# Deformable sampling from corner differences, tap sums on TensorE, and whole-image shifts in layer 3

## The edit

In layer 2, VectorE forms the differences of the padded image along x, along y and along both, once per image. TensorE transposes image and differences, and ScalarE evicts them in 9 blocks of 128 rows; the table row holds value, y difference, x difference and mixed difference, the table is 34 cells wide, and 9 contiguous DMAs write it. A sample takes two VectorE instructions (384 and then 192 elements wide) instead of one of ScalarE and three of VectorE. TensorE adds the nine weighted taps by accumulating products with the identity in PSUM; GpSimd only gathers. In layer 3, a shift DMA carries a whole image (1,156 elements a partition instead of 612), 64 DMAs an image instead of 128, into two buffers instead of three. The second stream has 166 steps an image instead of 161, and `PACE` is another string.

```diff
-PW = 37
+PW = 34
...
     def dve(self, dve, b):   # layer 2
-        yield from skip(6)
-        pp, fl, gt, om, ix, ii = self.pp, self.fl, self.gt, self.om, self.ix, self.ii[b % 2]
+        yield
+        pad = self.pad[0:96]
+        dve.wait_ge(*S("pad_act", b, 1))
+        dve.tensor_tensor(self.dx, pad[:, :, 1:1187], pad[:, :, 0:1186], AL.subtract).then_inc(*S.mark("slope", b, "x"))
+        dve.tensor_tensor(self.dy, pad[:, :, 34:1186], pad[:, :, 0:1152], AL.subtract).then_inc(*S.mark("slope", b, "y"))
+        dve.wait_ge(*S("slope", b, "x"))
+        dve.tensor_tensor(self.dxy, self.dx[:, :, 34:1186], self.dx[:, :, 0:1152], AL.subtract).then_inc(*S.mark("slope", b, "xy"))
+        yield
+        yield from skip(3)
+        pp, fl, gt, ix, ii = self.pp, self.fl, self.gt, self.ix, self.ii[b % 2]
...
-        dve.tensor_scalar(om, pp, -1.0, 1.0, AL.mult, AL.add).then_inc(*S.mark("index", b, "om"))
-        dve.wait_ge(*S("index", b, "om"))
-        for n, (p, q) in enumerate(((om, om), (om, pp), (pp, om), (pp, pp))):
-            i = dve.tensor_tensor(self.w4[:, n, :], p[:, 0, :], q[:, 1, :], AL.mult)
-        i.then_inc(*S.mark("index", b, "w"))
-        yield
-        yield from skip(3)
-        dve.wait_ge(*S("index", b, "w"))
...
+        def along_x(n):
+            gb = self.g[n % 6]
+            dve.wait_ge(*S(f"gather{n % 6}", b, n))
+            dve.scalar_tensor_tensor(gb[:, 0:384], gb[:, 384:768], pp[:, 1, n:n + 1], gb[:, 0:384], AL.mult, AL.add).then_inc(*S.mark("corner_x", b, n))
+
+        def along_y(n):
+            gb = self.g[n % 6]
+            dve.wait_ge(*S("corner_x", b, n))
+            dve.wait_ge(*S("back_pe", b, n // 9 - 2))
+            dve.scalar_tensor_tensor(self.tk[n // 9 % 2][:, n % 9, :], gb[:, 192:384], pp[:, 0, n:n + 1], gb[:, 0:192], AL.mult, AL.add).then_inc(*S.mark("corner_dve", b, n))
+
         for c in range(8):
-            tk = self.tk[c % 2]
             for k in range(9):
                 n = 9 * c + k
-                gb = self.g[n % 6]
-                dve.wait_ge(*S("corner_act", b, n))
-                dve.wait_ge(*S(f"gather{n % 6}", b, n))
-                for q in range(1, 4):
-                    if q > 1:
-                        dve.wait_ge(*S("chain2", b, n, q - 1))
-                    i = dve.scalar_tensor_tensor(tk[:, k, :], gb[:, 192 * q:192 * q + 192], self.w4[:, q, n:n + 1], tk[:, k, :], AL.mult, AL.add)
-                    if q < 3:
-                        i.then_inc(*S.mark("chain2", b, n, q))
-                i.then_inc(*S.mark("corner_dve", b, n))
-                if k == 1 and c:
+                along_x(n)
+                if n:
+                    along_y(n - 1)
+                if k == 0 and c:
                     weigh(c - 1)
                 if k == 7 and c:
-                    bk = back(c - 1)
-                if k > 6:
-                    next(bk, None)
+                    back(c - 1)
                 yield
+        along_y(71)
         weigh(7)
+        yield
         yield from skip(3)
-        run(back(7))
+        back(7)
...
     def act(self, act, b):
-        for c in range(8):
-            act.wait_ge(*S("xt_pe", b, c))
-            act.activation(self.xt[:, c, :], B("xt", b, c)[:, 0:192], ACT.Copy).then_inc(*S.mark("xt_act", b, c))
-        yield
-        yield
+        yield from skip(2)
+
+        def raw(c):
+            xt = self.xt[c % 3].rearrange("p a b -> p (a b)")
+            act.wait_ge(*S(f"img_out{c % 3}", b, c - 3))
+            for n in range(2):
+                act.wait_ge(*S("xt_pe", b, c, n))
+                act.activation(xt[:, 384 * n:384 * n + 384], B("xt", b, c, n)[:, 0:384], ACT.Copy).then_inc(*S.mark("xt_act", b, c, n))
+
+        raw(0)
         act.wait_ge(*S("off_pe", b, "o"))
         act.activation(self.of, B("off", b)[:, 0:256], ACT.Identity, bias=W["BO"]).then_inc(*S.mark("off_act", b))
         yield
-        yield
-        yield
-        yield
+        for c in range(1, 9):
+            raw(c)
+            yield
         yield from skip(3)
-
-        def corner(n):
-            act.wait_ge(*S(f"gather{n % 6}", b, n))
-            act.wait_ge(*S("index", b, "w"))
-            act.wait_ge(*S("back_pe", b, n // 9 - 2))
-            act.activation(self.tk[n // 9 % 2][:, n % 9, :], self.g[n % 6][:, 0:192], ACT.Copy, scale=self.w4[:, 0, n:n + 1]).then_inc(*S.mark("corner_act", b, n))
-
-        corner(0)
-        corner(1)
-        for n in range(72):
-            if n + 2 < 72:
-                corner(n + 2)
-            yield
-        yield
-        yield from skip(3)
+        yield from skip(72 + 1 + 3)
...
     def pe(self, pe, b):
-        pe.wait_ge(*S("gn2_dve", b, "out", 1))
-        for c in range(8):
-            ps, free = B.take(("xt", b, c), ("xt_act", b, c))
-            pe.wait_ge(*free)
-            for k in range(2):
-                i = pe.transpose(ps[:, 96 * k:96 * k + 96], self.xg[:, k, 128 * c:128 * c + 128], C["ID"][0:96, 0:96])
-            i.then_inc(*S.mark("xt_pe", b, c))
-        ps, free = B.take(("off", b), ("off_act", b))
+        ps, free = B.hold(("off", b), ("off_act", b))
         pe.wait_ge(*free)
...
+        def raw(c):
+            o = 128 * c
+            for n, two in enumerate(((self.pad[0:96], self.dy), (self.dx, self.dxy))):
+                ps, free = B.take(("xt", b, c, n), ("xt_act", b, c, n))
+                pe.wait_ge(*free)
+                if c == 0:
+                    pe.wait_ge(*S("slope", b, ("y", "xy")[n]))
+                for m, v in enumerate(two):
+                    for k in range(2):
+                        i = pe.transpose(ps[:, 192 * m + 96 * k:192 * m + 96 * k + 96], v[:, k, o:o + 128], C["ID"][0:96, 0:96])
+                i.then_inc(*S.mark("xt_pe", b, c, n))
+
+        raw(0)
+        yield
+        raw(1)
...
-            pe.wait_ge(*S("sum_pool", b, c, 3))
+            pe.wait_ge(*S("weigh", b, c))
             for k in range(2):
-                i = pe.transpose(ps[0:96, 128 * k:128 * k + 128], tk[:, 0, 96 * k:96 * k + 96], C["ID"])
-            i.then_inc(*S.mark("back_pe", b, c))
-            yield
-            B.drop(("back2", b, c))
+                for tap in range(9):
+                    i = pe.matmul(ps[0:96, 128 * k:128 * k + 128], tk[:, tap, 96 * k:96 * k + 96], C["ID"], start=tap == 0, stop=tap == 8)
+                    if tap % 3 == 2:
+                        if k == 1 and tap == 8:
+                            i.then_inc(*S.mark("back_pe", b, c))
+                            B.drop(("back2", b, c))
+                        yield
...
     def pool(self, pool, b):
-        def weigh(c):
-            tk = self.tk[c % 2]
-            pool.wait_ge(*S("weigh", b, c))
-            for n, w in enumerate((4, 2, 1)):
-                pool.tensor_tensor(tk[:, 0:w, :], tk[:, 0:w, :], tk[:, w:2 * w, :], AL.add).then_inc(*S.mark("sum_pool", b, c, n))
-                pool.wait_ge(*S("sum_pool", b, c, n))
-            pool.tensor_tensor(tk[:, 0, :], tk[:, 0, :], tk[:, 8, :], AL.add).then_inc(*S.mark("sum_pool", b, c, 3))
...
     def sp(self, sp, b):
-        i4 = img.rearrange("(y x) (j c) -> y x j c", y=PW, j=4)
-        sp.wait_ge(*S("xt_act", b, 7))
+        yield from skip(6 + 1 + 2)
         sp.wait_ge(*S("img_zero", 1, PW * PW // 128 * 128))
         sp.wait_ge(*S("out2", b - 2, 7))
-        n = 0
-        for r in range(4):
-            for cy in range(2):
-                for cx in range(2):
-                    dst = i4[r + 2 - cy:r + 31 - cy:4, 2 - cx:34 - cx, 2 * cy + cx, :].rearrange("b w c -> w b c")
-                    sp.dma_start(dst, self.xt[32 * r:32 * r + 32, :, :]).then_inc(*S.landed("img_out", b, n))
-                    n += 1
-        yield from skip(2 + 1 + 2 + 1 + 3 + 72 + 1 + 3)
+        for c in range(9):
+            sp.wait_ge(*S("xt_act", b, c, 1))
+            sp.dma_start(img[128 * c:128 * c + 128, :], self.xt[c % 3].rearrange("p a b -> p (a b)")).then_inc(*S.landed(f"img_out{c % 3}", b, c))
+            yield
+        yield from skip(3 + 72 + 1 + 3)
...
class Layer3
-        self.sh = [ar([128, 2, 612]) for _ in range(3)]
+        self.sh = [ar([128, 2, 1156]) for _ in range(2)]
         self.xf = self.xg
         self.c1 = [ar([128, 256]) for _ in range(2)]
-        self.s1 = [ar([128, 2, 512]) for _ in range(2)]
         self.gg = ar([128, 4, 1024])
+        self.s1 = [self.gg[:, 2 + side, :].rearrange("p (a b) -> p a b", a=2) for side in range(2)]
...
-            if u in (7, 9):
-                halves(1, (u - 7) // 2)
+            if u in (5, 7):
+                halves(1, (u - 5) // 2)
...
-            pe.wait_ge(*S(f"shift{u % 3}", b, u))
+            pe.wait_ge(*S(f"shift{side}", b, 2 * J + side))
             for n, (oy, ox) in enumerate(((0, 0), (1, 1), (2, 0))):
                 for t in range(2):
                     o = 2 * (6 * side + 3 * t + n)
-                    win = self.sh[u % 3][:, t, :].rearrange("p (a b) -> p a b", b=34)[:, oy:oy + 16, ox:ox + 32]
```

(146 more changed lines are left out.)

1 line of the change is left out of this document (removed).

## The program it belongs to

```python
x = x + L0(gn(x)); x = x + L1(gn(x))          # conv/mLSTM block; quantum-feature attention
# layer 2: deformable depthwise 3x3 convolution, x is (16, 192, 32, 32) f32
offset = conv3x3(gn(x), w_off) + b_off         # 18 planes: (dy, dx) of nine taps
py = hh + ky + off[:, :, 0]; px = ww + kx + off[:, :, 1]
y0, x0 = floor(py), floor(px); dy, dx = py - y0, px - x0
corners = [(y0, x0, (1-dy)*(1-dx)), (y0, x0+1, (1-dy)*dx), (y0+1, x0, dy*(1-dx)), (y0+1, x0+1, dy*dx)]
sampled = sum(gather(x_flat, yi, xi) * wgt * valid for yi, xi, wgt in corners)
x = x + einsum('bckhw,ck->bchw', sampled, w_def.reshape(c, 9))
# layer 3: 1x1 up to 510 channels, 2x2 FFT filter, depthwise 3x3 to 2x510, gelu gate, 1x1 down
h = einsum('bchw,oc->bohw', gn(x), w_in); h = irfft2(rfft2(patches(h)) * fft_w)
d = depthwise_conv3x3(h, w_dw); g = gelu(d[:, :510]) * d[:, 510:]
x = x + einsum('bchw,oc->bohw', g, w_out)
```

## Where the time went without the edit

| quantity | value |
|---|---|
| median of 3 runs (lowest to highest) | 9705.68 us (9693.55 to 9715.69) |
| profiled execution, its own time | 9698.38 us |
| profiled execution, span of the trace | 9696.7 us |
| busy share of the span: TensorE, VectorE, ScalarE, GpSimd | 76%, 65%, 39%, 20% |
| mean granted TensorE clock | 0.849 of full speed |

### One profiled run, no edit

How to read it: one execution, slowest core, us unless ns; L and a number is a source line. 1 busy time by engine, 2 the same in 40 slices (tenths; PEclk the granted TensorE clock), 3 DMA queues, 4 the chain that set the end, 5 groups by cost and what they waited for, 6 DMA issues and landing times.

```text
span 9696.7 us, 90769 instructions
## 1 busy us (share of the span) xinstructions
PE 7369.7 (76%) x30994; PEld 2983.0 (31%) x31150; DVE 6319.1 (65%) x11557; ACT 3820.5 (39%) x7464; POOL 1971.8 (20%) x1768
## 2 busy tenths in 40 slices
PE   7999999999999975667767766767766866766743
PEld 4444444444444431122222222222222222222211
DVE  4665555555565544477787687687687687677645
ACT  3433433333433423454354344345335435435411
POOL 0000000000000000043143144144134224224323
PEclk9999999999999986678877877877877887887866
DMA  0000000000000010045345345445444434534544
GB/s 33 7 7 7 7 7 13 7 7 7 8 7 7 7 57 16 13 145 146 96 142 147 104 132 151 108 127 154 113 123 142 126 108 142 141 100 142 143 121 134
DMA packets 292848, 777.34 MB, mean 80 GB/s; under 512 B 59302, under 2 KB 125938, under 8 KB 292004
## 3 DMA queue, kind: packets, MB, share of 16 engines
q0 software_dynamic: 92160, 453.06, 14.6%
q1 hardware_dynamic: 198916, 316.40, 12.9%
q10 hardware_dynamic: 1312, 2.07, 0.1%
HBM read 514.22 MB, written 96.49 MB: 63 GB/s over the span
## 4 chain that ended last, share of the span: by engine, by line
DVE 19%; PE 18%; SPq 8%; DMA 6%; issue 5%; ACT 5%; POOL 3%; DVEq 0%; POOLq 0%; ACTq 0%
DVE arena L2225 6%; SPq L2571 5%; PE ps L2536 4%; DVE arena L1802 4%; DMA arena<-img,arena 3%; PE ps L2092 2%; PE ps L2547 2%; SPq L2387 2%; PE ps L2517 2%; POOL arena L2349 2%; POOL arena L2355 2%; DVE arena L2205 1%; DMA arena<-arena 1%; PE ps L2055 1%; PE ps L2102 1%
## 5 line engine op out<-in xcount | busy, mean ns | idle before, releaser
L2225 DVE SCALAR_TENSOR_TENSOR arena<-arena 128x192 f32<-128x192 f32 x3456 | 1625.5, 488 | 319.7 <-ACT arena L2267 237.7
L2349 POOL DMA_INDIRECT arena<-img,arena x1152 | 1269.8, 1102 | 2651.5 <-DMA img<-arena 1962.0
L2536 PE MATMUL ps<-arena 128*64 128x512 f32 x3072 | 878.2, 693 | 234.6 <-DMA arena<-arena 233.8
L1802 DVE TENSOR_REDUCE arena<-ps 128x2 f32<-128x1024 f32 x768 | 892.6, 1217 | 249.2 <-PE ps L2071 242.9
L2092 PE MATMUL ps<-arena 128*64 128x512 f32 x3072 | 956.7, 720 | 1.7 <-ACT arena L1946 1.4
L1946 ACT ACTIVATE arena<-ps 128x512 f32<-128x512 f32 x1536 | 818.6, 599 | 181.4 <-PE ps L2102 179.1
L2267 ACT ACTIVATE arena<-arena 128x192 f32<-128x192 f32 x1152 | 502.3, 457 | 502.5 <-DMA arena<-img,arena 500.2
L964 POOL MEMSET arena<- 76x1024 bf16 x16 | 15.2, 948 | 3288.6 <-PE ps L990 3288.6
L1075 DVE TENSOR_TENSOR arena<-ps,arena 128x512 f32<-128x512 f32 x384 | 265.5, 691 | 607.5 <-PE ps L1028 482.6
L1108 ACT ACTIVATE arena<-ps,arena 128x128 f32<-128x128 f32 x1536 | 436.7, 367 | 544.9 <-PE ps L1023 544.5
L2102 PE MATMUL ps<-arena 32*128 32x512 bf16 x1536 | 379.7, 452 | 311.1 <-ACT arena L1953 204.8
(11 more groups left out here) (340 smaller groups left out, 11958.3 us busy)
## 6 DMA issues: line engine op xcount, KB each, us to landing
arena<-arena SPq DMA_DIRECT2D x2048, 76.5 KB, 2.1
img<-arena SPq DMA_DIRECT2D x256, 192.0 KB, 4.1
arena<-y SPq DMA_DIRECT2D x32, 768.0 KB, 5.6
arena<-img,arena POOLq DMA_INDIRECT x1152, 4.5
arena<-x SPq DMA_DIRECT2D x32, 384.0 KB, 6.5
y<-arena SPq DMA_DIRECT2D x32, 384.0 KB, 3.1
out<-arena SPq DMA_DIRECT2D x16, 768.0 KB, 4.3
arena<-x SPq DMA_DIRECT2D x16, 512.0 KB, 4.7
```

What stands on the lines that cost most here:

```text
L1802: dve.tensor_reduce(out, self.wides[B.at("max", b, g, n, h) // 2].rearrange("p (a b) -> p a b", a=2), AX.X, AL.max).then_inc(*S.mark("max_ ...
L2225: i = dve.scalar_tensor_tensor(tk[:, k, :], gb[:, 192 * q:192 * q + 192], self.w4[:, q, n:n + 1], tk[:, k, :], AL.mult, AL.add)
L2349: pool.indirect_dma_start(self.g[n % 6], None, img, bass.IndirectOffsetOnAxis(ap=ii[:, n:n + 1], axis=0)).then_inc(*S.landed(f"gather{n % ...
L2536: i = pe.matmul(ps[64 * t:64 * t + 64, :], self.dg[J % 2][:, o:o + 2, :].rearrange("p a b -> p (a b)"), win, start=n == 0, stop=n == 2)
```

## Expected

No engine was full; a chain hopping between engines, each taking both streams in program order, set the time. 38 us leaving less 12 us added gave 26 us an image, 390 us plus some 35 us tail: 9706 - 425, about 9280 us (9000 to 9580).

## Measured

Change in run time: -4.7%.

The changed kernel takes 9251.07 us (median of 4 runs, 9240.27 to 9264.84) against 9706.41 us (median of 4 runs): a ratio of 0.9533, 95% interval 0.9515 to 0.955, or 455 us less. The profiled execution took 9247.95 us, its span is 9246.0 us.

The account below looks back on a forecast made before the run.

Parts of the forecast that it names:

- The period becomes 26 us shorter over 15 periods, plus 35 us at the end: Whole kernel: 38 us leave the chain an image, 12 us enter; 390 us over 15 periods, some 35 us in the tail.
- The table writes' issue leaves, 13 us: SyncE: issue of the table writes, 3.7% of the period, leaves the chain because nine writes now trail the evictions; 13 us.
- Half of the shift copies' issue leaves, 14 us: SyncE: issue of the shift copies holds 7.7% of the period, 27 us; half of it leaves the chain, 14 us.
- GpSimd's tap sum leaves the chain, 11 us: GpSimd: its tap sum, 3.0% of the period, leaves the chain; 11 us an image.
- VectorE's saving is worth nothing on the chain: VectorE sampling: adds fall from 105 to 85 us, difference images cost about 8 us before the table; zero on the chain.
- The added TensorE work, at most 66 us, puts 12 us on the chain, the rest fitting into idle time: TensorE: 128 more back products and 56 more transposes an image, at most 66 us busy; 12 us reach the chain.
- The way to end slower: TensorE ahead of layer 1's attention matmuls: all 66 us reach the chain against 38 gained; about 10,130 us; slower, chance 0.13.

## Afterwards

### Why the prediction was right in its total, and where its steps missed

The forecast was 9280 us (9000 to 9580), faster with chance 0.84; 9251.07 us was measured. That the total came so close is luck. The forecast had 26 us a period from the new work and nothing from the new mixing string `PACE`. With the new work under the string of before, a steady period became 7 us shorter (354.7 to 347.8 us); the string took off the other 20 us (to 327.7 us).

The main cause of the measured outcome: the new work of layers 2 and 3 and the new string pay together and not apart. The new work takes ScalarE and GpSimd's adds out of the sampling, shortens VectorE's part and halves layer 3's DMA issues; under the new string the chain of waits (the work that ended last, followed back) then runs mostly on TensorE, 208 of 327 us a period where it had 105 of 355. The new work under the string of before took 9560 us, 148 us less than the kernel before (9708 us beside it); the new string on the old work took 10172 us, 463 us more; both together took 9251 us. The worths of the parts do not add up, since each depends on the others: undone one at a time from the changed kernel, the string costs 309 us, layer 3's change 249 us and the tap sum 189 us, 747 us of a gain of 455.

- *The period becomes 26 us shorter over 15 periods, plus 35 us at the end.* It became 27 us shorter in 13 periods and 6.6 us in one more; the end, from the last start of layer 1's marker, became 97 us shorter, of which layer 3's change alone gave 40. That no engine was full and that a chain hopping between engines set the time held. That time taken off this chain comes off the period did not: with layer 3's change alone, SyncE's part of the chain fell by 26 us a period and the period by 5 us, as work of TensorE and VectorE took its place.
- *The table writes' issue leaves, 13 us.* It did.
- *Half of the shift copies' issue leaves, 14 us.* 9 us left the chain of a period (27 to 18 us). Layer 3's change alone gave 112 us of run time, and undoing it under the new string cost 249 us, so its worth depends on the string, which the prediction did not consider.
- *GpSimd's tap sum leaves the chain, 11 us.* It did, and more: VectorE instructions beside those adds were slowed. An addition of two 1024-element inputs took 1825 to 1829 ns in the 14 cases in the kernel before that ran beside them, and 1215 to 1224 ns in the other two and in all of the changed kernel. The Trainium skill, "SBUF — State Buffer", section "Who interferes with whom", says that a VectorE instruction with two SBUF inputs contends with a GpSimd instruction that reads SBUF; this addition is such a case, and the trace agrees. The prediction had no term for this.
- *VectorE's saving is worth nothing on the chain.* This step failed. It was sized from shape alone: 12 us of busy time, with 488 and 689 ns for the two sampling instructions, which took 417 and 650 ns. VectorE was busy 264 us in a period before and 232 us after; the sampling adds had held 37 us of the chain, and left it.
- *The added TensorE work, at most 66 us, puts 12 us on the chain, the rest fitting into idle time.* This step failed too, in the share and not in the price: the added work is 42 us of busy time an image (645.8 and 140.7 us over 16 images for the new products and transposes, 67.1 and 49.6 us for the old), less than the bound, and a product of the tap sum took 280 ns where it was priced at up to 353, but the tap sum alone holds 36 us of the chain. With the tap sum alone moved to TensorE in the kernel before, the attention stage grew from 126 to 133 us and only 71 us of run time were gained.
- *The mixing string.* The prediction gave it no term, without a reason. It is worth 309 us on the new work. With the old string the store, load and statistics at the change of images stood on the chain at the head of the attention stage for 12 us, and TensorE, idle for 5.38 us just before, ran the next 72 instructions in 7.22 us at a granted clock of 0.56, where the following 72 took 4.03 us at 1.00; the stage took 138.3 us, against 119.8 us with the new string.
- *The way to end slower*, all added TensorE work reaching the chain at 10,130 us, did not occur. TensorE's busy time in a period rose by 19 us only (252 to 272), since its other work ran at a higher clock (0.80 to 0.89 over the steady periods): the depthwise products fell from 693 to 652 ns in the mean. This higher clock comes with the work and not with the string, since under the old string it was 0.88.

### What to carry to other kernels

When several engines take two interleaved streams in program order, price a change together with the interleaving: the same string was worth 309 us less on the new work and 463 us more on the old. A part that shortens a queue of DMA issues may show little until the interleaving is refitted (layer 3's change: 112 us alone, 249 us in the changed kernel), and an interleaving that is fitted to one kernel should be tried again after each such change. A share of the chain is not yet a saving: 26 us a period of SyncE's part left the chain and 5 us were gained. And once the chain runs through TensorE, work added there reaches it: 36 of the tap sum's 40 us a period did.

### What the runs showed of the hardware

An f32 matrix product appears as two matmul instructions and an f32 transpose as one; of the former, 30 back to back with 128 columns took 3.52 us in the changed kernel, 117 ns each, while the group's mean of one is 303 ns, since they overlap.

GpSimd's adds lengthened a 1024-element VectorE addition from 1222 ns to a median of 1826 ns in the kernel before, 2298 ns with adds on a scratch tile and 2635 ns with the tap sum undone. An operation with one such input was not spared: a multiplication and addition with two scalars over 1024 elements (L1709) took 1074 to 1080 ns in the kernel before in the 14 cases from 4050 us on that ran beside the adds, and 799 to 804 ns in the other 14. A reduction of 1024 elements from PSUM (L1802) took 1215 ns in the mean of 14 cases beside them and 1217 ns without them.

More TensorE work came with a higher granted clock: 0.71 to 0.86 in the entry stage, where its busy time rose from 69 us in 124.5 us to 82 us in 107.7 us. With the tap sum alone moved to TensorE it was 0.83 there, busy for 82 us in 115.1 us. With the old string, a stretch of the offset convolution behind a break in TensorE's work of 5.38 us took 7.22 us at a granted clock of 0.56, where the next, equal one took 4.03 us at 1.00; the two levels of the clock are 1.2 and 2.4 GHz, so the first ran mostly at the lower one. The Trainium skill, "TensorE: Matmul & The Clock Gate", section "What's actually happening", says that the clock is throttled by default and released by activity; the trace agrees.
